# Two homes per chunk for the sum over states, LayerNorm means on TensorE, and a new order of the work

### What is the reference?

```python
def ffn(x, w1, w2, w3):          # q(w) = clip(round(w / mean|w|), -1, 1), hidden width 1408
    return (sigmoid(x @ q(w1).T) * (x @ q(w2).T)) @ q(w3).T

def attn(x, W_x, W_dt, b_dt, A_log, D):
    xz = x @ W_x.T                               # 128 columns of dt_raw, 16 of b, 16 of c
    dt = softplus(dt_raw @ W_dt.T + b_dt)
    h[t] = exp(dt[t] * -exp(A_log)) * h[t-1] + dt[t] * b[t] * x[t]    # 512 channels x 16 states
    return sum_over_states(h[t] * c[t]) + x * D

x = x + 0.5 * ffn(layernorm(x), w1, w2, w3)      # LN0
x = x + attn(layernorm(x), ...)                  # LN1
x = x + 0.5 * ffn(layernorm(x), w1, w2, w3)      # LN2
```

### What does the change do?

- The sum over states has two homes for each chunk, `x2` (a ring of 3) and `y` (a ring of 2). The products of a pair of states are added by two DMAs issued together, when both are there; the ring of products holds two pairs. State 1's product no longer goes straight into `y`.
- There is no tile `x1` for the first residual: it is written into `x2`, and `y` starts as D times the normalised input. The DMA that added `x1` is gone.
- The means of LN0 and LN2 are four matmuls over the tile itself instead of a fold on GpSimd and one matmul. The squares of LN0 are now folded on GpSimd, where they were summed by TensorE.
- Ahead of the first scan, ScalarE makes a sign for half of w2 and all of w3, and VectorE takes one operation for each of these pieces. The streams around the first network and LN1 are reordered, three up products of the next chunk are computed early, and the first ReLU is on VectorE.
- All four tables have new places. The softplus tail on GpSimd is cut into four steps, and each of the four down products is placed alone.

```diff
-DBX_RING, PROD_RING, X_RING = 3, 3, 3
+DBX_RING, PAIR_RING, X_RING, Y_RING = 3, 2, 3, 2
...
-    up1=[0, 1, 1, 1, 2, 3, 20, 22, 30, 30, 31], down1=[50, 53],
-    up2=[53, 60, 70, 70, 70, 71, 72, 80, 92, 112, 123], down2=[151, 153], mean2=30, var2=33, spread2=53,
-    mean1=70, var1=71, spread1=73, xz=81, z0=91, z1=93, mean0=131, var0=131, spread0=143)
+    down1=[133, 133, 140, 141], down2=[153, 153, 153, 153], mean0=152, mean1=142, mean2=132, spread0=153,
+    spread1=150, spread2=141, up1=[1, 1, 1, 10, 41, 41, 41, 42, 80, 80, 80],
+    up2=[142, 142, 143, 150, 151, 152, 152, 152, 152, 152, 152], var0=153, var1=143, var2=140, xz=151, z0=151,
+    z1=152)
 AT_ACT = dict(
-    gate1=[0, 0, 1, 2, 11, 12, 12, 20, 22, 30, 31], hi1=[0, 0, 10, 11, 12, 20, 20, 22, 31, 32, 40],
-    gate2=[60, 70, 71, 80, 81, 90, 92, 101, 111, 120, 120],
-    hi2=[72, 80, 80, 90, 92, 102, 110, 111, 112, 121, 130], square2=22, std2=41, x_hi2=50, square1=72, std1=82,
-    dt_raw=102, z0=111, z1=112, logs=120, square0=120, std0=122, x_hi0=142, d_xln=100)
+    d_xln=152, dt_raw=101, gate1=[0, 2, 10, 11, 20, 21, 30, 32, 32, 32, 41],
+    gate2=[80, 90, 91, 92, 111, 120, 120, 122, 130, 131, 132], hi1=[2, 11, 20, 21, 22, 31, 32, 41, 41, 41, 42],
+    hi2=[100, 100, 100, 120, 130, 130, 130, 131, 140, 140, 140], logs=120, square0=121, square1=72, square2=50,
+    std0=140, std1=82, std2=60, x_hi0=150, x_hi2=62, z0=110, z1=120)
 AT_DVE = dict(
-    hid1=[1, 2, 3, 11, 12, 20, 22, 23, 31, 32, 40], res1=[53, 62],
-    hid2=[63, 72, 73, 82, 83, 93, 102, 112, 113, 123, 123], res2=[152, 153], centre2=23, recip2=43, norm2=51,
-    centre1=73, recip1=92, norm1=100, centre0=123, recip0=132, norm0=142)
+    centre0=122, centre1=73, centre2=50, hid1=[2, 10, 12, 13, 22, 23, 32, 40, 42, 42, 43],
+    hid2=[90, 92, 93, 112, 120, 122, 122, 131, 133, 133, 140], norm0=142, norm1=92, norm2=63, recip0=140,
+    recip1=91, recip2=62, res1=[62, 71], res2=[153, 153])
 AT_POOL = dict(
-    lo1=[2, 2, 12, 12, 21, 21, 30, 31, 32, 40, 40], lo2=[81, 81, 91, 102, 110, 111, 121, 121, 130, 132, 140],
-    fold_x2=20, fold_sq2=31, x_lo2=51, softplus=132, fold_x0=92, x_lo0=152, add_x1=112, add_odds=10)
+    add_y=30, fold_sq0=131, fold_sq2=50, lo1=[21, 30, 30, 30, 40, 40, 41, 42, 42, 42, 42],
+    lo2=[112, 112, 112, 131, 132, 132, 132, 132, 132, 132, 132], softplus=[131, 131, 132, 140], x_lo0=150,
+    x_lo2=70)
...
-        EVENS, ODDS = NS // 2, NS // 2 - 1
-
-        def evens_before(c, n):
-
-            return EVENS * c + (n + 1) // 2
-
-        def odds_before(c, n):
-
-            return ODDS * c + max(0, n // 2 - 1)
-
-        def prod_use(c, n):
-
-            return (NS - 1) * c + (n if n == 0 else n - 1)
-
-        def prod_user(use):
-
-            c, i = divmod(use, NS - 1)
-            return c, (i if i == 0 else i + 1)
-
-        def wait_x1_added(engine, c):
-
-            if first(c):
-                engine.wait_ge(first_x1_added, 1)
-            else:
-                engine.wait_ge(x1_added, 16 * c)
+        PAIRS = NS // 2
+
+        def x2(c):
+
+            return sums[:, c % X_RING, :, :]
+
+        def y(c):
+
+            return sums[:, X_RING + c % Y_RING, :, :]
+
+        def pairs_added(c, n):
+
+            return 32 * (PAIRS * (c // 2) + n)
+
+        def prod_of(c, n):
+            return prod[:, 2 * ((NS * c + n) // 2 % PAIR_RING) + n % 2, :, :]
...
+        W2_READY = [2, 4, 5, 6]
+        BY_SIGN = 2
+        UP_EARLY = 3
...
+        def softplus_step(waits, engine, c, par, h):
+
+            if h == 0:
+                waits.wait_ge(sp_w, c + 1)
+                engine.tensor_tensor(sp_t[:, :, :], sp_e[:, :, :], sp_t[:, :, :], ALU.subtract).then_inc(sp_tail, 1)
+            elif h == 1:
+                waits.wait_ge(sp_tail, 3 * c + 1)
+                waits.wait_ge(sp_ln, c + 1)
+                engine.tensor_tensor(sp_t[:, :, :], sp_l[:, :, :], sp_t[:, :, :], ALU.add).then_inc(sp_tail, 1)
+            elif h == 2:
+                waits.wait_ge(sp_tail, 3 * c + 2)
+                engine.tensor_tensor(dt[:, par, :, :], dt[:, par, :, :], sp_t[:, :, :], ALU.add).then_inc(sp_tail, 1)
+            else:
+                waits.wait_ge(sp_tail, 3 * c + 3)
+                engine.tensor_tensor(u[:, par, :, :], dt[:, par, :, :], xln[:, :, :], ALU.mult).then_inc(u_done, 1)
...
+                ffn_down(0, 0, m)
+            ln_var_of(0, 2, True, ln0_bank)
+            for m in range(2, KD):
+                ffn_down(0, 0, m)
+            ln_spread_of(0, 2, ln0_bank)
             pe.wait_ge(ln_out[0], 1)
-            ln_mean_of(1, 1, None)
-            ln_var_of(1, 1, True)
+            pe.wait_ge(down_read, 2)
+            ln_mean_of(1, 1, x2(0))
+            ln_var_of(1, 1)
             ln_spread_of(1, 1)
+            pe.wait_ge(ln_hi[0], 2)
+            pe.wait_ge(ln_lo[0], 2)
+            ffn_up(1, 0, 0)
             pe.wait_ge(params_loaded, 16 * 6)
             project_dt_raw(0)
-            ln_var_of(0, 2, True, ln0_bank)
-            project_dt(0, 0, stat)
-            project_dt(0, 1, z1_bank)
-            ln_spread_of(0, 2, ln0_bank)
-            project_bc(0, bc_bank)
-            pe.wait_ge(z_read, KD)
+            project_dt(0, 0, decay[0])
+            project_dt(0, 1, decay[1])
+            project_bc(0, stat)
+            for h in range(1, UP_EARLY):
+                ffn_up(1, 0, h)
...
+                        pe.wait_ge(y_added, 16 * c)
+                        ln_mean_of(2, c, x2(c - 1))
...
+                        pe.wait_ge(x_loaded[c % 2], 16 * (c // 2 + 2))
+                        ln_mean_of(0, c + 3, x_in[:, c % 2, :, :])
                     if now == AT_PE["var0"]:
-                        ln_var_of(0, c + 3)
+                        ln_var_of(0, c + 3, True)
...
             def d_times_xln(c):
                 act.wait_ge(ln_out[1], c + 1)
-                if c >= X_RING:
-                    act.wait_ge(x2_stored[c % X_RING], 16 * (c // X_RING))
+                if c >= Y_RING:
+                    act.wait_ge(y_added, 16 * (c - 1))
                 for m in range(KD):
-                    ins = nc.scalar.activation(x2[:, c % X_RING, m, :], xln[:, m, :], ACT.Copy, scale=dpar[:, m:m + 1])
+                    ins = nc.scalar.activation(y(c)[:, m, :], xln[:, m, :], ACT.Copy, scale=dpar[:, m:m + 1])
                 ins.then_inc(d_xln_done, 1)
...
+            def sign(m, lo, hi, n):
+                act.wait_ge(thr_step, 3 * m + 3)
+                act.wait_ge(abs_summed_act, ACT_QUARTERS[m])
+                q, w = weights(m, lo, hi)
+                nc.scalar.activation(q, w, ACT.Sign, bias=thr[:, m, 0:1]).then_inc(sign_ready, 1)
+
+            for i in range(BY_SIGN, 4):
+                sign(1, W_CUTS[i], W_CUTS[i + 1], i)
             for h in range(KH):
                 gate(0, 0, h)
                 if h:
                     hidden_hi(0, 0, h - 1)
+                if 1 <= h <= 4:
+                    sign(2, W_CUTS[h - 1], W_CUTS[h], h)
...
+            act.wait_ge(dt_raw_mm, 1)
+            nc.scalar.activation(dt_raw[:, :], stat[:, 0, :], ACT.Copy).then_inc(dt_raw_done, 1)
+            for m in range(KD):
+                act.wait_ge(z_done, m // 2 + 1)
+                nc.scalar.activation(sp_e[:, m, :], decay[m // 2][:, m % 2, :], ACT.Abs, bias=bdt[:, m:m + 1]).then_inc(z_read, 1)
+            read_bc(0)
+            softplus_logs(0)
             act.wait_ge(a_ready, 1)
-            for m in range(KD):
-                read_z(0, m, 0, stat if m < 2 else z1_bank)
-            read_bc(0, bc_bank)
-            softplus_logs(0)
-            ln_hi_of(0, 2, 0)
+            d_times_xln(0)
+            act.wait_ge(first_relu, KD)
...
             def times_c(c, n):
                 g = NS * c + n
                 group = g // ROWS
                 dve.wait_ge(c_loaded[group % 2], 16 * (group // 2 + 1))
-                if n == 1:
-                    if not first(c):
-                        dve.wait_ge(y_added, 16 * c)
-                elif prod_use(c, n) >= PROD_RING:
-                    cb, nb = prod_user(prod_use(c, n) - PROD_RING)
-                    if nb % 2 == 0:
-                        dve.wait_ge(even_added, 16 * (evens_before(cb, nb) + 1))
-                    else:
-                        dve.wait_ge(odd_added, 16 * (odds_before(cb, nb) + 1))
+                if g // 2 >= PAIR_RING:
+                    before = g // 2 - PAIR_RING
+                    dve.wait_ge(pair_added[before // PAIRS % 2], pairs_added(before // PAIRS, before % PAIRS + 1))
...
+            def quantise_signed(m, nth, lo, hi):
+
+                q, w = weights(m, lo, hi)
+                dve.wait_ge(sign_ready, nth)
+                nc.vector.scalar_tensor_tensor(out=q, in0=w, scalar=thr[:, m, 0:1], in1=q,
+                                               op0=ALU.is_gt, op1=ALU.min).then_inc(quantised, 1)
+
+            def first_relu_of(m):
+                dve.wait_ge(z_read, 2 * (m // 2) + 2)
```

(182 more changed lines are left out.)

75 lines of the change are left out of this document (25 added, 50 removed).

### What does the profiler show before the change?

How to read it: one execution, slowest core, us unless ns; L and a number is a source line. 1 busy time by engine, 2 the same in 40 slices (tenths; PEclk the granted TensorE clock), 3 DMA queues, 4 the chain that set the end, 5 groups by cost and what they waited for, 6 DMA issues and landing times.

```text
span 877.3 us, 13894 instructions
## 1 busy us (share of the span) xinstructions
PE 661.1 (75%) x4896; PEld 545.5 (62%) x4896; DVE 691.4 (79%) x1087; ACT 543.5 (62%) x1151; POOL 681.8 (78%) x531
## 2 busy tenths in 40 slices
PE   4576695559978898779869896979788994247468
PEld 4455484347857686668758674868576873136357
DVE  4984599578978799669967997879877996799821
ACT  5421676756696569746894679566965687256232
POOL 0282398889899899969997999798997989689212
PEclk9987896669998999789969998899978996759869
DMA  9300259955886487675777588558756666776400
GB/s 359 112 1 1 97 108 205 193 109 123 184 181 138 97 183 171 135 153 130 161 169 154 128 177 193 121 113 187 162 123 140 151 146 155 176 154 141 90 1 25
DMA packets 42550, 121.60 MB, mean 139 GB/s; under 512 B 5872, under 2 KB 14832, under 8 KB 42480
## 3 DMA queue, kind: packets, MB, share of 16 engines
q0 software_dynamic: 19008, 69.21, 41.7%
q1 hardware_dynamic: 23472, 51.49, 18.6%
HBM read 47.03 MB, written 4.46 MB: 59 GB/s over the span
## 4 chain that ended last, share of the span: by engine, by line
DVE 30%; PE 18%; POOL 16%; ACT 14%; issue 13%; DMA 8%; DVEq 0%; POOLq 0%; ACTq 0%
DVE states L868 16%; PE work L394 14%; POOL shared L1066 8%; DMA shared<-shared 7%; DVE shared L890 5%; PE stat L394 4%; POOL hid_lo L1052 4%; ACT decay L692 2%; DVE q L927 2%; DVE q L923 2%; POOL square L288 2%; POOL shared L1077 1%; ACT sp_e L668 1%; DVE hid L834 1%; ACT square L613 1%
## 5 line engine op out<-in xcount | busy, mean ns | idle before, releaser
L394 PE MATMUL work<-x_hi,q 128*128 128x256 f16 x1408 | 336.0, 286 | 45.9 <-issue 18.3
L1066 POOL TENSOR_TENSOR shared<-shared,b_row 128x1024 f32<-128x1024 f32 x128 | 339.7, 2655 | 9.6 <-DVE states L868 6.9
L394 PE MATMUL work<-x_lo,q 128*128 128x256 f16 x1408 | 335.1, 285 | 0.0
L868 DVE TENSOR_TENSOR_SCAN states<-decay,last_state,shared 128x256 f32<-128x256 f32 x448 | 302.6, 738 | 11.3 <-ACT decay L692 5.7
L692 ACT ACTIVATE decay<-shared,a_neg 128x256 f32<-128x256 f32 x512 | 219.8, 467 | 72.4 <-DVE states L868 69.2
L1052 POOL TENSOR_TENSOR hid_lo<-hid,hid_hi 128x256 f16<-128x256 f32 x176 | 143.5, 927 | 81.0 <-ACT hid_hi L643 81.0
L394 PEld LDWEIGHTS work<-x_hi,q 128*128 128x128 f16 x1408 | 145.0, 103 | 72.9 <-issue 37.5
L394 PE MATMUL work<-hid_hi,q 128*128 128x256 f16 x704 | 172.1, 290 | 20.0 <-POOL hid_lo L1052 18.4
L890 DVE TENSOR_TENSOR shared<-states,c_row 128x1024 f32<-128x1024 f32 x128 | 155.8, 1217 | 34.0 <-DMA shared<-shared 27.9
L394 PE MATMUL work<-hid_lo,q 128*128 128x256 f16 x704 | 171.6, 289 | 0.0
L394 PEld LDWEIGHTS work<-x_lo,q 128*128 128x128 f16 x1408 | 144.3, 102 | 25.0 <-issue 1.0
(11 more groups left out here) (105 smaller groups left out, 737.2 us busy)
## 6 DMA issues: line engine op xcount, KB each, us to landing
shared<-shared POOLq DMA_DIRECT2D x125, 512.0 KB, 5.5
b_row<-bc_dram SPq DMA_DIRECT2D x32, 512.0 KB, 4.5
c_row<-bc_dram SPq DMA_DIRECT2D x32, 512.0 KB, 5.4
x_in<-xT SPq DMA_DIRECT2D x8, 512.0 KB, 5.6
shared<-x POOLq DMA_DIRECT2D x7, 512.0 KB, 10.0
outT<-shared SPq DMA_DIRECT2D x7, 512.0 KB, 3.2
shared<-w1T SPq DMA_DIRECT2D x4, 704.0 KB, 8.4
shared<-w2T SPq DMA_DIRECT2D x4, 704.0 KB, 12.4
```

The source lines that it names most:

```text
L394: return nc.tensor.matmul(out, lhsT, rhs, start=start, stop=stop)
L868: nc.vector.tensor_tensor_scan(out=states[:, k, :], data0=decay[pair][:, k % 2, :], data1=dbx[:, g % DBX_RING, k, :], initial=state, op0=A ...
L1066: nc.gpsimd.tensor_tensor(dbx[:, g % DBX_RING, :, :], u[:, par, :, :], bcast(b_row[:, group % 2, n % ROWS, :]), ALU.mult).then_inc(dbx_don ...
```

### How long did it take before?

| | before |
|---|---|
| time, median of 3 | 877.09 us (874.38 to 880.31) |
| profiled execution | 879.1 us, span 877.3 us |
| DVE busy | 691.4 us (79%) |
| POOL busy | 681.8 us (78%) |
| PE busy | 661.1 us (75%), mean granted clock 0.87 |
| ACT busy | 543.5 us (62%) |
| accumulating DMAs from GpSimd | 125 of 512 KB, 5.5 us from issue to landing |
| first scan / last scan start | 106.4 us / 822.3 us |

### What did the forecast say?

GpSimd was taken as the engine nearest its limit, busy 81.5 of 90 us a chunk. From 877 us, 31 us in the chunks and 6 us at the start came off: 840 us, range 806 to 874 us.

### Did it help?

New time over old: 0.956, so faster.

The changed kernel takes 838.37 us (836.17 to 840.57) against 876.04 us for the kernel before, measured again beside it: a ratio of 0.956, 95% interval 0.953 to 0.959. The profiled execution of the changed kernel has a span of 836.7 us.

A forecast was written before the change was run, and what follows sets the result against it.

The forecast's parts named there:

- The stage of the scans: Loop over chunks: of 6.5 us a chunk from less work and less waiting, 4.5 counted; 7 chunks give about 31 us.
- the start: Ahead of the first scan: ScalarE signs replace VectorE weight comparisons, the down stage starts earlier; net 6 us.
- A second y takes it away.: At each chunk's odd-sum add: a second y removes a stall of 3.5 to 4 us a chunk.
- one stall: GpSimd's 24.6 us before the odd-sum DMA and VectorE's 27.9 us before products are the same stall seen twice.
- The load of GpSimd: In each chunk GpSimd loses two folds (4.8 us) and gets one of squares (2.0): 2.8 us less work.
- The new order: In the slower case, the bunched new order costs 2.5 us in each of 7 chunks (18 us).
- the waits for hidden units: In each chunk these waits stay, one reason to count 4.5 of 6.5 us as gain.
- The signs on ScalarE: Ahead of the first scan, signs replace weight comparisons on VectorE (4.57 and 4.83 us on the chain).
- The danger named, adds in pairs that land later,: Back-to-back pair adds land later and delay the product two pairs on: 0.5 us for each of 64 pairs.
- the other side's sum: Slower case: 32 us for pairs plus 18 us for order, giving 890 us; slower by over 1%: 0.12.

### Why the prediction came out on its number, and which of its steps did not hold

The forecast of 840 us, faster, held: the measured time is 838.37 us, and the range of 806 to 874 us holds it. The stage of the scans became 32.0 us shorter (31 forecast), the start came 9.9 us earlier (6 forecast), and 1.3 us were lost after the last scan. What was said to lie behind these terms was right only in part, so that the sum met the time so closely is partly luck.

**The main cause.** At the end of each chunk GpSimd adds the second partial sum `y` into `x2` by an accumulating DMA, and must wait until the adds of the last products have landed. In the kernel before, that DMA stood so early in GpSimd's stream that the engine stood there 24.6 us in seven chunks. In the changed kernel the DMA stands two states later and waited 1.1 us. With that one entry put back in the changed kernel, both tiles `y` kept, GpSimd waited 45.5 us there and the kernel took 873.0 us instead of 838.4. The wait reached VectorE in two ways. The first adds of the new chunk went out behind it, and the ring of two pairs of products was full: VectorE stood 28.2 us before products (0.2 in the changed kernel). And the inputs `dbx` of the scans came late: 13.3 us (2.5 in the changed kernel).

In that run nothing ran on GpSimd from 276.1 to 282.9 us, and `dbx` work that stood behind the waiting DMA started right after it. The Trainium skill says in "PSUM — Partial Sum Buffer", section Engine vs sequencer instructions, that the queues of ScalarE, VectorE and GpSimd are strict FIFO. The trace agrees with it at this place. The Trainium skill says in "DMA: Bandwidth & Descriptors", section Rules for kernel authors, that an accumulating DMA beside another access of the same bytes must wait for the earlier DMA's semaphore; no run here leaves the wait out. What can be chosen is where in the stream it stands.

**"A second y takes it away."** This step was wrong. It took the waits of VectorE (27.9 us) and of GpSimd (24.6 us) for one stall and the second tile for its cure. With the second `y` alone in the kernel before, VectorE's wait for the home went and the time did not move (876.9 us, ratio 1.0003): from 190 to 690 us VectorE waited 28.2 us instead of 6.5 for TensorE's results for the LayerNorms, and GpSimd still stood 20 us before its DMA. In the changed kernel a single home, with `y` also written later, cost 6.5 us beyond what the early place cost (879.5 against 873.0 us, of two sets of runs).

**The load of GpSimd.** The folds that went off GpSimd were counted with 2.8 us a chunk among the gains, because its busy share was the highest. Over five chunks in the middle its work fell by 2.1 us a chunk (85.6 to 83.5). As a price it was not borne out: 2.4 us a chunk of GpSimd work put back in six chunks, without a wait, cost 1.3 us for 14.5 us of work, while TensorE got 12.4 us less to do from 190 to 690 us. With both folds put back, the one of `x2` one state behind the last add, GpSimd waited 22.7 us for the landing in front of that fold, and the kernel took 861.8 us. That wait was not in the sum at all. With the mean of LN2 on TensorE GpSimd doesn't have it, and in the kernel before, whose last add stood earlier, it was 2.4 us.

**The new order.** The prediction held it for neutral or for a risk, and counted that the waits for hidden units would stay. GpSimd's wait for `hid_hi` in the 500 us from 190 us fell from 20.5 us to none. The later place of the last add did not pay in the old order: with a second `y`, a later add and the steps of LN2 one state later in the kernel before, the time rose to 918.5 us. There the variance of LN2 stood in TensorE's stream ahead of the first network's down products, and TensorE waited 49.3 us before it instead of 5.9. Which parts of the new order the changed kernel needs was not tried.

**How much of the 32 us is the place of the add** stays open. With the early place the changed kernel's stage of the scans takes 719.9 us, 36.0 us more than with the late one and 4.0 us more than in the kernel before; but the wait there is 45.5 us, where the kernel before had 24.6. In proportion, 34.6 us of time for 45.5 of waiting makes about 19 us for 24.6, an estimate that takes a us of this wait to cost the same in both kernels, which no run shows. The other 13 us would go with the new order, the waits for hidden units and the lighter load, which no run took alone.

**The start.** The signs on ScalarE were to bring the earlier start. Without them, and all else as changed, the first scan starts at 98.2 us and the kernel takes 840.9 us. That is 1.7 us later than in the changed kernel, and 3.6 us later than in two runs with the changed kernel's code there and the granted clock of this run (0.95 up to 94 us). So most of the 9.9 us came from the other changes ahead of the first scan. The first network's down stage ends 7.7 us earlier (67.2 against 74.9 us), and 70.2 us in the run without signs; the steps between it and the first scan became 2.2 us shorter. These changes were not separated.

**The danger named, adds in pairs that land later,** showed in its mechanism and was small: the landing went from 5.5 to 6.6 us in the median, and GpSimd waited 9.0 us and VectorE 2.2 us for landings in the whole execution, not the 32 us of the other side's sum. It is small only with the late place of the last add: with the early one, VectorE stood 28.2 us for the landings of the first pairs.

### What carries over to other kernels?

An engine that is busy 90% of a stretch need not be bound by its work if it stands still at one instruction. Look for the longest waits in its stream, ask what stands behind them, for other engines too, and try the waiting instruction further back, where what it waits for has landed. Here a second buffer alone was worth nothing, and a second buffer with a later place in the old order lost 42.7 us; the gain came where buffer, place and order moved together. Two engines that wait for the same event are not one stall: try which of the two waits is paid for.

### What did the runs show that was not expected?

- 14.5 us of additional work on an engine that was already busy 94% of the stretch cost 1.3 us (with 12.4 us of work off TensorE), while 45.5 us of standing at one place of its stream cost 34.6 us. The changed kernel's waits there are all under 1.5 us, and the work could fill them; the long wait held up the first adds of each chunk and the inputs of the scans.
- The same 512 KB accumulating DMA landed in 4.5 to 4.7 us when issued after all others had landed, and in 8.8 to 10.2 us when issued right behind two others. The slower one belongs to the faster kernel: TensorE waited 8.1 us for its landing in six chunks, where GpSimd and VectorE had stood much longer.
